# Attention layer in fp32r: the row maxima taken by pairs of heads, with two 64-row products in place of one 128-row product

## Chip, cores and metric

One Trainium2 chip, one core of it. The metric is the device time in microseconds (us) of one execution of the whole program, which has two layers. The change is in the first, the attention layer.

## What is computed

`x` is 16 images of 256 channels by 1024 positions, in float32. The first layer is group norm, q, k and v (a 768x256 product), softmax attention with 4 heads of 64 channels over the 1024 positions, an output projection, and a residual. The second layer (depthwise convolution, linear attention in windows, MLP) is not touched.

```
xn = group_norm(x, n_weight, n_bias)
qkv = jnp.einsum('oc,bcn->bon', qkv_w, xn_flat) + qkv_b[None, :, None]
q, k, v = (qkv[:, 0], qkv[:, 1], qkv[:, 2])
a = jax.nn.softmax(jnp.einsum('bhci,bhcj->bhij', q, k) * sc, axis=-1)
o = jnp.einsum('bhij,bhcj->bhci', a, v).reshape(B, Cc, N)
proj = jnp.einsum('oc,bcn->bon', p_w, o) + p_b[None, :, None]
return x + proj.reshape(B, Cc, H, W)
```

## The kernel before

Every float32 operand of a product is split in two fp32r parts, upper and lower (`qk_u` and `qk_l` for q and k, `p_u` and `p_l` for the probabilities, and so on), and each product is the sum of two or three products of parts.

**An image is 32 steps.** The work of the attention is laid out by `(h, j)`: head `h` of 0 to 3, tile `j` of 0 to 7 of 128 key positions. In each step the kernel does `scores` (lines 366 to 380: the transposed scores of 128 keys against 1024 queries, 4 matmuls of 512 columns), ScalarE takes the exponential into `p_f` (L525) and its upper part `p_u` (L530), GpSimd the lower part `p_l` (L815), and two steps later (`LAG`) `weigh` (lines 382 to 398, 6 matmuls of 512 columns) multiplies by the values and adds into `av`. `weigh` of tile 0 of a head comes at `j` = 2 of its steps, and waits until VectorE's `copy_out` (L671) has copied the head before out of `av`.

**Row maxima.** The scores have keys on the partitions, but softmax subtracts a maximum for each query. So `row_scores` (L343 to L353) computes each head's scores once more, roughly, with the queries on the partitions: rank `i` of 8 is 128 queries against 1024 keys, 2 matmuls of 512 columns over all 128 partitions. The 128 partitions hold the upper q twice against the upper and the lower k: `qry1` and `key1`, copies that DMAs have stacked (`stack1`, L232, 4 DMAs a head of 256 KB; `stack2`, L240, 2 more that only `scores` needs). VectorE reduces each rank to one negated maximum a row (`row_max`, L653). After 8 ranks `turn_max` (L364) turns `neg_max`, [128, 8], on TensorE, and `place_max` (L661) writes it into rows of `qry2`, where `scores` of the next head adds it.

**What sets the order.** Each engine has its own program. A table of constants says in which step a piece of work stands, and every engine walks the same steps: `MAX_AT` puts the ranks of head `h + 1` in `j` = 2, 2, 2, 3, 3, 4, 4, 5 of head `h`, `TURN_AT` its `turn_max` in `j` = 6, `V_AT` the values in (0, 0) and (0, 1), `QK_AT` the q and k of heads 2 and 3 (pair 1) in (0, 5) and (0, 7) and those of heads 0 and 1 of the next image (pair 0) in (2, 6) and (2, 7), `PROJ_AT` the projection in (1, 0), (1, 1), (3, 0), (3, 1). In a step TensorE does `scores`, the ranks, `turn_max`, `values`, `weigh`, then `qk`, `group` and `project`.

**Three PSUM slots.** All products but `av` go through 3 slots of [128, 1024] in strict turn, in the order of `products0`. A product waits until the reader of the third product before it has let its slot go: ScalarE's exponential for `scores`, VectorE's reduction for a rank, VectorE's `lower_qk` (L635, after ScalarE's `copy_qk`, L503) for q and k.

**SyncE's queue.** It issues all DMAs in program order: after `lower_qk` of pair 1, `stack1` of heads 2 and 3 (8 DMAs), `stack2` of head 2, then the store of the image before (`y`, L271), then the load of the next `x` and so on. ScalarE's `begin_y` (L571) in step (1, 3) overwrites `yt` and so waits for that store.

Of the kernel before, what the change touches and what calls it, by code (L numbers as in the profile page):

```python
# [6 lines left out]
P = 128  # L7
# [23 lines left out]
HEADS0 = 4  # L31


MAX_AT = (2, 2, 2, 3, 3, 4, 4, 5)
TURN_AT = 6
V_AT = ((0, 0), (0, 1))
QK_AT = {1: ((0, 5), (0, 7)), 0: ((2, 6), (2, 7))}
STATS_AT, GROUP_AT, AFFINE_AT = (1, 6), ((2, 0), (2, 1)), (2, 1)
NORM_AT = ((2, 2), (2, 3))
EMPTY_AT, RECIPROCAL_AT, OUT_AT = 1, 2, 5  # L40
# [4 lines left out]
def products0(first, last):  # L45

    order = []
    for h in range(HEADS0):
        for j in range(8):
            order.append(("scores", h, j))  # L50
            if not (last and h == 3):
                order += [("max", (h + 1) % HEADS0, i) for i in range(8) if MAX_AT[i] == j]
                if j == TURN_AT:
                    order.append(("maxT", (h + 1) % HEADS0))
            order += [("v", u) for u in range(2) if V_AT[u] == (h, j)]
            order += [("qk", 1, what) for what in range(2) if QK_AT[1][what] == (h, j)]
            if not last:
                order += [("group", second) for second in (False, True) if GROUP_AT[second] == (h, j)]
                order += [("qk", 0, what) for what in range(2) if QK_AT[0][what] == (h, j)]
            order += [("proj", 1, m) for m in range(2) if PROJ_AT[1][m] == (h, j)]  # L60
            if not first:
                order += [("proj", 0, m) for m in range(2) if PROJ_AT[0][m] == (h, j)]
    order.append(("pass", 0))
    return order
# [1 line left out]


HEAD_ORDER = ([("group", False), ("group", True), ("qk", 0, 0), ("qk", 0, 1)]
              + [("max", 0, i) for i in range(8)] + [("maxT", 0)])
TAIL_ORDER = [("proj", 0, 0), ("proj", 0, 1)]  # L70


# [38 lines left out]
def layer0(nc, x, vectors, qkv_wT, p_wT, y):  # L111
# [15 lines left out]
    with ExitStack() as ctx:  # L127
# [3 lines left out]
        def sem(name):  # L131
            return ctx.enter_context(nc.semaphore(name))
# [23 lines left out]
        qry1, qry2 = sb("qry1", [P, HEADS0, N], F32R), sb("qry2", [P, 2, N], F32R)  # L156
        v_on = sb("v_on", [P, JT, HEADS0 // 2, 3, HD], F32R)
        v_lo = sb("v_lo", [P, JT, HEADS0 // 2, 3, HD], F32R)
        neg_max = sb("neg_max", [P, JT])
        p_f = sb("p_f", [P, WHOLE_RING, N])  # L160
        p_u, p_l = sb("p_u", [P, RING, N], F32R), sb("p_l", [P, RING, N], F32R)
        ln_sum, rec = sb("ln_sum", [P, N]), sb("rec", [P, N])
# [35 lines left out]

        stacked1 = [sem(f"stacked1_{h}") for h in range(HEADS0)]
        stacked2 = [sem(f"stacked2_{h}") for h in range(HEADS0)]  # L200
        const_step, shift_made = sem("const_step"), sem("shift_made")
        stats_waited, waited = sem("stats_waited"), sem("waited")
        GN_OPS = 16

# [92 lines left out]
        def _(pe):  # L297
# [40 lines left out]
                                 [(qkv_u[:, k, 2 * C:], qkv_l[:, k, 2 * C:]) for k in range(CT)])  # L338
                mm.then_inc(to.full, 1)

            def row_scores(sl, b, h, i):


                if i == 0:
                    pe.wait_ge(stacked1[h % HEADS0], 4 * DMA * (b + h // HEADS0 + 1))
                to = sl["max", h % HEADS0, i]
                if needed(to.emptied):
                    pe.wait_ge(to.free, to.emptied)
                out = to.tile
                for n in halves:  # L350
                    mm = nc.tensor.matmul(out[:, n], qry1[:, h % HEADS0, i * P:(i + 1) * P], key1[:, h % HEADS0, n],  # L351
                                          start=True, stop=True)
                mm.then_inc(to.full, 1)  # L353

            def turn_max(sl, h):

                for i in range(5, 8):
                    it = sl["max", h, i]
                    pe.wait_ge(it.free, it.filled)
                to = sl["maxT", h]  # L360
                if needed(to.emptied):
                    pe.wait_ge(to.free, to.emptied)
                out = to.tile
                nc.tensor.transpose(out[0:JT, 0:P], neg_max[:], ident[:]).then_inc(to.full, 1)  # L364

            def scores(sl, b, h, j):

                s, jj = h % 2, slice(j * P, (j + 1) * P)
                if j == 0:
                    pe.wait_ge(stacked2[h], 2 * DMA * (b + 1))  # L370
                to = sl["scores", h, j]
                if needed(to.emptied):
                    pe.wait_ge(to.free, to.emptied)
# [55 lines left out]
            pe.wait_ge(weights_split, 4)  # L429
            qk(head_slots, 1, 0, 0)  # L430
            qk(head_slots, 1, 0, 1)
            for i in range(JT):
                row_scores(head_slots, 0, 0, i)
            turn_max(head_slots, 0)
            it = head_slots["maxT", 0]
            pe.wait_ge(it.free, it.filled)
            pe.wait_ge(bias_made, 1)
# [1 line left out]
            def image(b, sl, first=False, last=False):  # L439
                for h in range(HEADS0):  # L440
                    for j in range(JT):
                        scores(sl, b, h, j)
                        if not (last and h == 3):
                            for i in range(JT):
                                if MAX_AT[i] == j:
                                    row_scores(sl, b, h + 1, i)
                            if j == TURN_AT:
                                turn_max(sl, (h + 1) % HEADS0)
                        for u in range(2):
                            if V_AT[u] == (h, j):  # L450
                                values(sl, u)
                        if j >= LAG:
                            if h == 0 and j == LAG:
                                it = sl["v", 0]
                                pe.wait_ge(it.free, it.filled)
                                it = sl["v", 1]
                                pe.wait_ge(it.free, it.filled)
                            weigh(b, h, j - LAG)
                        elif h > 0:
                            weigh(b, h - 1, JT - LAG + j)  # L460
# [167 lines left out]
        def _(dve):  # L628
# [16 lines left out]
                nc.vector.tensor_tensor(values(v_lo, u), src[:].rearrange("p (j e d) -> p j e d", e=2, d=HD),  # L645
                                        values(v_on, u).bitcast(F32), ALU.subtract).then_inc(it.free, 1)

            def row_max(sl, h, i):

                it = sl["max", h, i]  # L650
                dve.wait_ge(it.full, it.filled)
                src = it.tile
                nc.vector.tensor_reduce(neg_max[:, i:i + 1], src[:], AX.X, ALU.max, negate=True).then_inc(it.free, 1)  # L653

            def place_max(sl, h):

# [98 lines left out]
            for i in range(JT):  # L755
                row_max(head_slots, 0, i)
            dve.wait_ge(consts_made, 1)
            dve.wait_ge(rows_made, 6)
            place_max(head_slots, 0)

            def image(b, sl, first=False, last=False):
                for h in range(HEADS0):
                    for j in range(JT):
                        if j == LAG and not (first and h == 0):
                            copy_out(4 * b + h, (h - 1) % HEADS0)
                        if not (last and h == 3):
                            for i in range(JT):
                                if MAX_AT[i] == j:
                                    row_max(sl, (h + 1) % HEADS0, i)
                            if j == TURN_AT:  # L770
                                place_max(sl, (h + 1) % HEADS0)
# [870 lines left out]
```

## Time and profile before

| | |
|---|---|
| time, median of 3 runs | 3130.14 us (3128.51 to 3141.73) |
| the profiled execution's own time | 3133.88 us |
| its span | 3132.2 us |
| mean granted TensorE clock | 0.946 |
| busy: TensorE, VectorE, ScalarE, GpSimd | 2710.1, 1945.4, 1973.8, 1948.2 us |
| VectorE's 512 reductions of ranks (L653) | 601.3 us |
| TensorE's 1024 matmuls of ranks (L351) | 311.0 us |

The profile gives the busy time of each engine, and for groups of instructions how long the engine sat idle before them and which instruction ended that. The end of a matmul is modelled, so neighbouring matmuls overlap in it, and the distance from one start to the next tells more than a duration. An image of the attention layer takes about 129.6 us, so 16 of them about two thirds of the span.

### The profile page before, as it was taken

The numbers are of one execution on the slowest core, as the hardware profiler recorded it, in microseconds if no ns is written. First come the engines' busy times: TensorE is split into PE (matmuls) and PEld (weight loads), VectorE is DVE, ScalarE is ACT, GpSimd is POOL, SyncE is SP. The second block draws the span as 40 slices with busy tenths as digits, with TensorE's granted clock in tenths as the row PEclk, the third lists the DMA queues.
The fourth block names the chain that finished last, engine by engine and source line by source line (L and its number), as shares of the span: only waits on it lengthen the run. The fifth ranks groups of instructions, "written<-read, shape, count | busy, mean of one in ns | idle before, by whom it ended". The sixth has DMA issues, their size and how long they took to land. (4 is left out here: it accounts for less than half of the span.)

```text
span 3132.2 us, 36803 instructions
## 1 busy us (share of the span) xinstructions
PE 2710.1 (87%) x12136; PEld 2150.5 (69%) x12136; DVE 1945.4 (62%) x2013; ACT 1973.8 (63%) x2136; POOL 1948.2 (62%) x810
## 2 busy tenths in 40 slices
PE   4999898998999989899898998985788788888787
PEld 3776676776767767677676776763567667667666
DVE  3555555555555555555545556434989999999983
ACT  3766666676666766666666666662666666666664
POOL 2767677676776767767677676774454644644643
PEclk8999999999999999999999999996889999999998
DMA  2232212322123221332213312122001011010000
GB/s 67 54 80 62 74 40 68 86 54 74 40 75 79 54 74 40 80 75 53 74 40 88 79 40 74 41 54 95 14 38 44 27 41 40 27 54 27 27 28 27
DMA packets 51777, 172.58 MB, mean 55 GB/s; under 512 B 7827, under 2 KB 10134, under 8 KB 51734
## 3 DMA queue, kind: packets, MB, share of 16 engines
q1 hardware_dynamic: 51734, 172.02, 20.7%
q8 instruction: 25, 0.41, 0.1%
q14 instruction: 18, 0.15, 0.0%
HBM read 37.77 MB, written 33.55 MB: 23 GB/s over the span
## 5 line engine op out<-in xcount | busy, mean ns | idle before, releaser
L815 POOL TENSOR_TENSOR p_l<-p_f,p_u 128x1024 fp32r<-128x1024 f32 x512 | 1226.4, 2402 | 608.0 <-ACT p_u L530 605.3
L525 ACT ACTIVATE p_f<-slot 128x1024 f32<-128x1024 f32 x512 | 524.3, 1024 | 462.1 <-PE slot L378 458.1
L653 DVE TENSOR_REDUCE neg_max<-slot 128x1 f32<-128x1024 f32 x512 | 601.3, 1219 | 261.7 <-PE slot L351 260.7
L530 ACT CAST p_u<-p_f 128x1024 fp32r<-128x1024 f32 x512 | 537.5, 1050 | 16.2
L1362 DVE SCALAR_TENSOR_TENSOR x<-y_pad,tap,x 128x1024 f32<-128x1024 f32 x256 | 448.8, 1807 | 7.8 <-ACT x L1209 7.7
L376 PE MATMUL slot<-qry,key 128*128 128x512 f32 x1024 | 342.1, 416 | 56.8 <-ACT p_f L525 50.0
L351 PE MATMUL slot<-key,qry 128*128 128x512 f32 x1024 | 311.0, 415 | 85.8 <-DMA key<-qk_l 56.2
L392 PE MATMUL av<-p_u,v_on 128*128 128x512 f32 x1024 | 335.4, 409 | 22.6 <-DVE o_n L671 22.6
L1554 POOL TENSOR_SCALAR q_w<-q_w 128x1024 f32<-128x1024 f32 x32 | 88.8, 2775 | 393.2 <-ACT q_w L1244 393.2
L397 PE MATMUL av<-p_l,v_on 128*128 128x512 f32 x1024 | 328.1, 402 | 2.2 <-POOL p_l L815 2.2
L378 PE MATMUL slot<-qry,key 128*128 128x512 f32 x1024 | 329.4, 403 | 0.0
L394 PE MATMUL av<-p_u,v_lo 128*128 128x512 f32 x1024 | 328.3, 402 | 0.0
L351 PEld LDWEIGHTS slot<-key,qry 128*128 128x128 f32 x1024 | 187.0, 194 | 174.9 <-DMA key<-qk_l 70.1
L376 PEld LDWEIGHTS slot<-qry,key 128*128 128x128 f32 x1024 | 193.4, 196 | 116.5 <-ACT p_f L525 61.0
L392 PEld LDWEIGHTS av<-p_u,v_on 128*128 128x128 f32 x1024 | 187.8, 193 | 76.3 <-issue 28.8
L378 PEld LDWEIGHTS slot<-qry,key 128*128 128x128 f32 x1024 | 200.5, 196 | 48.9
L397 PEld LDWEIGHTS av<-p_l,v_on 128*128 128x128 f32 x1024 | 196.0, 192 | 51.5 <-POOL p_l L815 3.6
L394 PEld LDWEIGHTS av<-p_u,v_lo 128*128 128x128 f32 x1024 | 197.3, 193 | 46.7
L635 DVE SCALAR_TENSOR_TENSOR qk_l<-slot,vecs,qk_u 128x1024 fp32r<-128x1024 f32 x64 | 82.2, 1284 | 210.5 <-ACT qk_u L503 210.0
L503 ACT ACTIVATE qk_u<-slot,vecs 128x1024 fp32r<-128x1024 f32 x64 | 71.6, 1118 | 150.4 <-PE slot L303 150.4
L645 DVE TENSOR_TENSOR v_lo<-slot,v_on 128x1024 fp32r<-128x1024 f32 x32 | 39.2, 1225 | 199.4 <-ACT v_on L513 199.4
L1076 PE MATMUL slot<-w_u,x_u 128*113 128x512 f32 (+2 forms) x288 | 123.2, 428 | 44.5 <-POOL x_l L1570 44.5
(171 smaller groups left out, 5062.5 us busy)
## 6 DMA issues: line engine op xcount, KB each, us to landing
qry<-qk_u SPq DMA_DIRECT2D x128, 256.0 KB, 4.8
key<-qk_u SPq DMA_DIRECT2D x128, 256.0 KB, 4.7
xt<-in_x SPq DMA_DIRECT2D x16, 1024.0 KB, 4.7
key<-qk_l SPq DMA_DIRECT2D x64, 256.0 KB, 5.0
qry<-qk_l SPq DMA_DIRECT2D x64, 256.0 KB, 4.6
layer_out<-yt SPq DMA_DIRECT2D x16, 1024.0 KB, 5.9
y_in<-layer_out SPq DMA_DIRECT2D x16, 1024.0 KB, 4.8
out<-res SPq DMA_DIRECT2D x16, 1024.0 KB, 4.0
```

The costliest lines, as they stand in the source:

```text
L351: mm = nc.tensor.matmul(out[:, n], qry1[:, h % HEADS0, i * P:(i + 1) * P], key1[:, h % HEADS0, n], start=True, stop=True)
L376: nc.tensor.matmul(out[:, n], key1[:, h, jj], qry1[:, h, n], start=True, stop=False)
L378: mm = nc.tensor.matmul(out[:, n], key2[:, s, jj], qry2[:, s, n], start=False, stop=True)
L392: nc.tensor.matmul(av[:, n], upper, p_u[:, r, n], start=(j == 0), stop=False)
L394: nc.tensor.matmul(av[:, n], lower, p_u[:, r, n], start=False, stop=False)
L397: mm = nc.tensor.matmul(av[:, n], upper, p_l[:, r, n], start=False, stop=(j == JT - 1))
L525: nc.scalar.activation(p_f[:, g % WHOLE_RING, :], src[:], ACT.Exp, scale=SCALE).then_inc(it.free, 1)
L530: nc.scalar.copy(p_u[:, g % RING, :], p_f[:, g % WHOLE_RING, :]).then_inc(p_u_ready, 1)
L653: nc.vector.tensor_reduce(neg_max[:, i:i + 1], src[:], AX.X, ALU.max, negate=True).then_inc(it.free, 1)
L815: nc.gpsimd.tensor_tensor(p_l[:, g % RING, :], p_f[:, g % WHOLE_RING, :], p_u[:, g % RING, :].bitcast(F32), ALU.subtract).then_inc(p_l_rea ...
L1076: mm = nc.tensor.matmul(o, l, r, start=(n == 0), stop=(n == len(terms) - 1))
L1362: nc.vector.scalar_tensor_tensor(out=image_view(x1[:, t, :]), in0=y_pad[:, t, dy:dy + SIDE, dx:dx + SIDE], scalar=tap[:, t, 3 * dy + dx:3 ...
```

## The change

The ranks no longer use the stacked copies. A rank now belongs to a pair of heads and not to one: 128 queries against 512 keys, for both heads of the pair at once. Its two matmuls have 64 rows each: head 0 of the pair stands in partitions 0 to 63 of `qk_u`, head 1 in 64 to 127 (`own(e)`), and they write the two halves of a slot. Only the upper q times the upper k is taken, and no lower k. There are 16 ranks a pair, so 32 an image as before, and VectorE's reduction of a slot now gives two numbers a row (`part_max`); `join_max` combines the two halves of the keys after the sixteenth rank. `copy_qk` waits for `max_made`, since `qk_u` is now read by the ranks. The ranks of pair 1 stand in steps (0, 6) to (1, 5), those of pair 0 of the next image in (2, 7) to (3, 5), and q and k of both pairs come one or two steps sooner. `scores` itself waits for `stacked1`.

```diff
-MAX_AT = (2, 2, 2, 3, 3, 4, 4, 5)
+MAX_AT = {1: spread((((0, 6), 1), ((0, 7), 2), ((1, 0), 2), ((1, 1), 2), ((1, 2), 2), ((1, 3), 2), ((1, 4), 3), ((1, 5), 2))),
+          0: spread((((2, 7), 1), ((3, 0), 2), ((3, 1), 2), ((3, 2), 3), ((3, 3), 3), ((3, 4), 3), ((3, 5), 2)))}
+RANKS = 16
-QK_AT = {1: ((0, 5), (0, 7)), 0: ((2, 6), (2, 7))}
+QK_AT = {1: ((0, 3), (0, 5)), 0: ((2, 5), (2, 6))}
...
-            def row_scores(sl, b, h, i):
+            def row_scores(sl, pairs, pair, i):
                 if i == 0:
-                    pe.wait_ge(stacked1[h % HEADS0], 4 * DMA * (b + h // HEADS0 + 1))
-                to = sl["max", h % HEADS0, i]
+                    pe.wait_ge(qk_u_ready, 2 * pairs)
+                to = sl["max", pair, i]
...
-                for n in halves:
-                    mm = nc.tensor.matmul(out[:, n], qry1[:, h % HEADS0, i * P:(i + 1) * P], key1[:, h % HEADS0, n],
+                queries, keys = slice(i // 2 * P, (i // 2 + 1) * P), halves[i % 2]
+                for e in range(2):
+                    mm = nc.tensor.matmul(out[:, halves[e]], qk_u[own(e), 0, queries], qk_u[own(e), 1, keys],
                                           start=True, stop=True)
...
-                for i in range(5, 8):
-                    it = sl["max", h, i]
-                    pe.wait_ge(it.free, it.filled)
+                pe.wait_ge(max_made, pairs)
...
             def scores(sl, b, h, j):
                 if j == 0:
+                    pe.wait_ge(stacked1[h], 4 * DMA * (b + 1))
                     pe.wait_ge(stacked2[h], 2 * DMA * (b + 1))
...
             def copy_qk(sl, pairs, pair, what):
+                if needed(pairs - 1):
+                    act.wait_ge(max_made, pairs - 1)
...
-                nc.vector.tensor_reduce(neg_max[:, i:i + 1], src[:], AX.X, ALU.max, negate=True).then_inc(it.free, 1)
+                nc.vector.tensor_reduce(part_max[:, i % 2, :, i // 2:i // 2 + 1],
+                                        src[:].rearrange("p (e n) -> p e n", e=2), AX.X, ALU.max,
+                                        negate=True).then_inc(it.free, 1)
+            def join_max(sl, pair):
...
+                nc.vector.tensor_reduce(neg_max[:].rearrange("p e i -> p (e i)"),
+                                        part_max[:].rearrange("p n e i -> p (e i) n"), AX.X, ALU.min).then_inc(max_made, 1)
```

How the order moves, at three places. TensorE in step (0, 2) of a middle image, before (L376 and L378 are `scores`, L351 the ranks, L392 to L397 `weigh`):

```order
L376 MATMUL slot<-qry,key 128x512 x2
L378 MATMUL slot<-qry,key 128x512 x2
L345 REGISTER_ALU
L351 MATMUL slot<-key,qry 128x512 x4
L348 REGISTER_ALU
L351 MATMUL slot<-key,qry 128x512 x2
L386 REGISTER_ALU
L390 ISA
L392 MATMUL av<-p_u,v_on 128x512 x2
L394 MATMUL av<-p_u,v_lo 128x512 x2
L397 MATMUL av<-p_l,v_on 128x512 x2
```

After the change nothing stands between `scores` and `weigh` in this step, nor in (2, 2). The ranks of pair 1 begin in (0, 6), where TensorE now has (L383 and L385 are `scores`, L359 the ranks, L370 `turn_max`, L399 to L404 `weigh`):

```order
L383 MATMUL slot<-qry,key 128x512 x2
L385 MATMUL slot<-qry,key 128x512 x2
L352 ISA
L355 REGISTER_ALU
L359 MATMUL slot<-qk_u 128x512 x2
L365 REGISTER_ALU
L370 MATMUL slot<-ident,neg_max 8x128
L397 REGISTER_ALU
L399 MATMUL av<-p_u,v_on 128x512 x2
L401 MATMUL av<-p_u,v_lo 128x512 x2
L404 MATMUL av<-p_l,v_on 128x512 x2
```

Before, this step had `scores`, `turn_max` and `weigh` only. VectorE from step (1, 0) to (1, 2), after the change (L701 adds a projection to `yt`, L690 is `copy_out`, L662 the reduction of a rank):

```order
L662 TENSOR_REDUCE part_max<-slot 128x2 x2
L701 TENSOR_TENSOR yt<-slot,yt 128x1024
L660 REGISTER_ALU
L662 TENSOR_REDUCE part_max<-slot 128x2 x2
L699 REGISTER_ALU
L701 TENSOR_TENSOR yt<-slot,yt 128x1024
L687 ISA
L689 REGISTER_ALU
L690 COPY o_n<-av 64x1024
L662 TENSOR_REDUCE part_max<-slot 128x2
```

Before, no rank stood in (1, 0) and (1, 1), and the first `copy_out` was followed by three ranks of the next head.

## Rows read from the trace of the kernel before

**Rows 1.** Page, busy time: us (share of the span) xinstructions

```profile
PE 2710.1 (87%) x12136; PEld 2150.5 (69%) x12136; DVE 1945.4 (62%) x2013; ACT 1973.8 (63%) x2136; POOL 1948.2 (62%) x810
```

**Rows 2.** Windows, TensorE, one image: from:to, us, PE busy, clock, DMA share, GB/s

```profile
959.73:975.40 15.67, 14.59 (x86) 1.00 0.15 33
975.40:996.13 20.73, 20.14 (x86) 1.00 0.00 0
996.13:1003.57 7.44, 7.44 (x33) 1.00 0.46 96
1003.57:1023.55 19.98, 15.15 (x57) 0.91 0.71 201
1023.55:1034.71 11.16, 10.02 (x46) 1.00 0.03 6
1034.71:1062.52 27.81, 25.91 (x103) 0.94 0.08 17
1062.52:1069.96 7.44, 7.44 (x33) 1.00 0.46 96
1069.96:1089.30 19.34, 17.93 (x78) 1.00 0.43 99
```

**Rows 3.** Waits of TensorE in that image: us, times, longest

```profile
PE slot L376 <- ACT p_f L525: 3.3, 1, 3.3
PE slot L351 <- DMA key<-qk_l: 2.9, 2, 1.5
PE av L392 <- DVE o_n L671: 1.4, 1, 1.4
...
PE slot L351 <- ACT p_f L525: 0.3, 1, 0.3
```

**Rows 4.** Timeline of TensorE, step (0, 2): start us, us, [idle before <-releaser]

```profile
970.04 0.63 PE L376 MATMUL slot<-qry,key 128*128 128x512 f32 x2
970.51 0.62 PE L378 MATMUL slot<-qry,key 128*128 128x512 f32 x2
...
973.97 0.65 PE L392 MATMUL av<-p_u,v_on 128*128 128x512 f32 x2
```

**Rows 5.** Timeline of VectorE, the same step

```profile
972.55 1.23 DVE L671 COPY o_n<-av 64x1024 f32<-64x1024 f32 x1
```

**Rows 6.** Groups by line in the same image: busy us, mean ns, idle before

```profile
L815 POOL TENSOR_TENSOR p_l<-p_f,p_u 128x1024 fp32r<-128x1024 f32 x33 | 79.1, 2402 | 36.8 <-ACT p_u L530 36.6
L653 DVE TENSOR_REDUCE neg_max<-slot 128x1 f32<-128x1024 f32 x32 | 37.6, 1219 | 16.1 <-PE slot L351 16.1
...
L525 ACT ACTIVATE p_f<-slot 128x1024 f32<-128x1024 f32 x32 | 32.8, 1024 | 27.6 <-PE slot L378 27.6
```

**Rows 7.** Groups by line over the whole span

```profile
L635 DVE SCALAR_TENSOR_TENSOR qk_l<-slot,vecs,qk_u 128x1024 fp32r<-128x1024 f32 x64 | 82.2, 1284 | 210.5 <-ACT qk_u L503 210.0
L503 ACT ACTIVATE qk_u<-slot,vecs 128x1024 fp32r<-128x1024 f32 x64 | 71.6, 1118 | 150.4 <-PE slot L303 150.4
```

**Rows 8.** Timeline of VectorE, step (1, 1): the projection added to `yt`

```profile
1003.84 1.23 DVE L682 TENSOR_TENSOR yt<-slot,yt 128x1024 f32<-128x1024 f32 x1 [2.56 <-PE slot L303]
```

**Rows 9.** Timeline of SyncE's queue: last stacking DMA, store of `y`

```profile
1008.59 1.09 SPq L240 DMA_DIRECT2D qry<-qk_l  x1
1010.13 0.40 SPq L271 DMA_DIRECT2D layer_out<-yt  x1
```

**Rows 10.** Timeline of ScalarE, step (1, 3): `begin_y`

```profile
1016.02 2.19 ACT L571 ACTIVATE yt<-xt,out_bias 128x1024 f32<-128x1024 f32 x2 [3.64 <-DMA layer_out<-yt]
```

**Rows 11.** Timeline of TensorE, step (1, 5)

```profile
1019.17 1.22 PE L376 MATMUL slot<-qry,key 128*128 128x512 f32 x2 [3.30 <-ACT p_f L525]
...
1022.62 0.63 PE L394 MATMUL av<-p_u,v_lo 128*128 128x512 f32 x2
```

**Rows 12.** Timeline of VectorE, step (2, 2)

```profile
1037.86 1.23 DVE L671 COPY o_n<-av 64x1024 f32<-64x1024 f32 x1
```

**Rows 13.** TensorE's rank instructions in that image: duration ns min/median/max

```profile
L351 PEld LDWEIGHTS slot<-key,qry x64: 186/188/331, 970.7 to 1082.9; 128*128 128x128 f32 x64
L351 PE MATMUL slot<-key,qry x64: 387/393/628, 971.0 to 1083.2; 128*128 128x512 f32 x64
```

More of the change, by code:

```diff
@@ L31, with spread @@
 HEADS0 = 4
-MAX_AT = (2, 2, 2, 3, 3, 4, 4, 5)
+def spread(counts):
+    return [at for at, count in counts for _ in range(count)]
+MAX_AT = {1: spread((((0, 6), 1), ((0, 7), 2), ((1, 0), 2), ((1, 1), 2), ((1, 2), 2), ((1, 3), 2), ((1, 4), 3), ((1, 5), 2))),
+          0: spread((((2, 7), 1), ((3, 0), 2), ((3, 1), 2), ((3, 2), 3), ((3, 3), 3), ((3, 4), 3), ((3, 5), 2)))}
+RANKS = 16
 TURN_AT = 6
 V_AT = ((0, 0), (0, 1))
-QK_AT = {1: ((0, 5), (0, 7)), 0: ((2, 6), (2, 7))}
+QK_AT = {1: ((0, 3), (0, 5)), 0: ((2, 5), (2, 6))}
 STATS_AT, GROUP_AT, AFFINE_AT = (1, 6), ((2, 0), (2, 1)), (2, 1)
@@ L50, in products0 @@
             order.append(("scores", h, j))
[L51 to L54, printed above, removed]
+            order += [("max", pair, i) for pair in range(2) for i in range(RANKS)
+                      if MAX_AT[pair][i] == (h, j) and not (last and pair == 0)]
+            if j == TURN_AT and not (last and h == 3):
+                order.append(("maxT", (h + 1) % HEADS0))
             order += [("v", u) for u in range(2) if V_AT[u] == (h, j)]
@@ L68 @@
 HEAD_ORDER = ([("group", False), ("group", True), ("qk", 0, 0), ("qk", 0, 1)]
-              + [("max", 0, i) for i in range(8)] + [("maxT", 0)])
+              + [("max", 0, i) for i in range(RANKS)] + [("maxT", 0)])
 TAIL_ORDER = [("proj", 0, 0), ("proj", 0, 1)]
@@ L158, in layer0 @@
         v_lo = sb("v_lo", [P, JT, HEADS0 // 2, 3, HD], F32R)
-        neg_max = sb("neg_max", [P, JT])
+        part_max, neg_max = sb("part_max", [P, 2, 2, JT]), sb("neg_max", [P, 2, JT])
         p_f = sb("p_f", [P, WHOLE_RING, N])
@@ L200, in layer0 @@
         stacked2 = [sem(f"stacked2_{h}") for h in range(HEADS0)]
-        const_step, shift_made = sem("const_step"), sem("shift_made")
+        const_step, shift_made, max_made = sem("const_step"), sem("shift_made"), sem("max_made")
         stats_waited, waited = sem("stats_waited"), sem("waited")
@@ L349, in row_scores, with turn_max @@
                 out = to.tile
-                for n in halves:
-                    mm = nc.tensor.matmul(out[:, n], qry1[:, h % HEADS0, i * P:(i + 1) * P], key1[:, h % HEADS0, n],
+                queries, keys = slice(i // 2 * P, (i // 2 + 1) * P), halves[i % 2]
+                for e in range(2):
+                    mm = nc.tensor.matmul(out[:, halves[e]], qk_u[own(e), 0, queries], qk_u[own(e), 1, keys],
                                           start=True, stop=True)
                 mm.then_inc(to.full, 1)
-            def turn_max(sl, h):
-                for i in range(5, 8):
-                    it = sl["max", h, i]
-                    pe.wait_ge(it.free, it.filled)
+            def turn_max(sl, pairs, h):
+                pe.wait_ge(max_made, pairs)
                 to = sl["maxT", h]
@@ L363, in turn_max @@
                 out = to.tile
-                nc.tensor.transpose(out[0:JT, 0:P], neg_max[:], ident[:]).then_inc(to.full, 1)
+                nc.tensor.transpose(out[0:JT, 0:P], neg_max[:, h % 2, :], ident[:]).then_inc(to.full, 1)
             def scores(sl, b, h, j):
@@ L431, in _ @@
             qk(head_slots, 1, 0, 1)
-            for i in range(JT):
-                row_scores(head_slots, 0, 0, i)
-            turn_max(head_slots, 0)
+            for i in range(RANKS):
+                row_scores(head_slots, 1, 0, i)
+            turn_max(head_slots, 1, 0)
             it = head_slots["maxT", 0]
@@ L442, in image @@
                         scores(sl, b, h, j)
[L443 to L448, printed above, removed]
+                        for pair in (0, 1):
+                            for i in range(RANKS):
+                                if MAX_AT[pair][i] == (h, j) and not (last and pair == 0):
+                                    row_scores(sl, 2 * b + 3 - pair, pair, i)
+                        if j == TURN_AT and not (last and h == 3):
+                            turn_max(sl, 2 * b + 1 + (h + 1) // 2, (h + 1) % HEADS0)
                         for u in range(2):
@@ L646, in lower_v, with row_max @@
                                         values(v_on, u).bitcast(F32), ALU.subtract).then_inc(it.free, 1)
-            def row_max(sl, h, i):
-                it = sl["max", h, i]
+            def row_max(sl, pair, i):
+                it = sl["max", pair, i]
                 dve.wait_ge(it.full, it.filled)
                 src = it.tile
-                nc.vector.tensor_reduce(neg_max[:, i:i + 1], src[:], AX.X, ALU.max, negate=True).then_inc(it.free, 1)
+                nc.vector.tensor_reduce(part_max[:, i % 2, :, i // 2:i // 2 + 1],
+                                        src[:].rearrange("p (e n) -> p e n", e=2), AX.X, ALU.max,
+                                        negate=True).then_inc(it.free, 1)
+            def join_max(sl, pair):
+                for i in range(RANKS - SLOTS, RANKS):
+                    it = sl["max", pair, i]
+                    dve.wait_ge(it.free, it.filled)
+                nc.vector.tensor_reduce(neg_max[:].rearrange("p e i -> p (e i)"),
+                                        part_max[:].rearrange("p n e i -> p (e i) n"), AX.X, ALU.min).then_inc(max_made, 1)
             def place_max(sl, h):
@@ L754, in _ @@
             lower_qk(head_slots, 1, 0, 1)
-            for i in range(JT):
+            for i in range(RANKS):
                 row_max(head_slots, 0, i)
+            join_max(head_slots, 0)
             dve.wait_ge(consts_made, 1)
@@ L765, in image @@
                             copy_out(4 * b + h, (h - 1) % HEADS0)
[L766 to L771, printed above, removed]
+                        for pair in (0, 1):
+                            for i in range(RANKS):
+                                if MAX_AT[pair][i] == (h, j) and not (last and pair == 0):
+                                    row_max(sl, pair, i)
+                        if j == TURN_AT and not (last and h == 3):
+                            if h % 2:
+                                join_max(sl, (h + 1) // 2 % 2)
+                            place_max(sl, (h + 1) % HEADS0)
                         for u in range(2):
```

## The prediction, made before the run

> **What bounds the kernel now.** The busy row [rows 1] puts TensorE at 87% and no other engine over 63%, so I asked what TensorE does and waits for in one image of the attention layer. The stage windows [rows 2] cut one image, 129.57 us, at the steps that matter: (0,0) to (0,2), (0,3) to (0,7), (1,0) and (1,1), (1,2) to (1,5), (1,6) to (2,1), (2,2) to (2,7), (3,0) and (3,1), (3,2) to (3,7). In (1,0)/(1,1) and (3,0)/(3,1) TensorE is busy all the time. In the rest it waits, longest for ScalarE's exponential, then for the stacking DMAs ahead of the first rank, then for `copy_out` [rows 3]. Starts of successive matmuls are 0.47 us apart for two [rows 4], so I take 0.232 us for one of 512 columns: 0.93 for `scores`, 1.39 for `weigh`, 0.46 for a rank, 2.78 for the 12 matmuls of q or k, 1.39 for the 6 of a projection. By that an image holds 64 x 0.232 = 14.8 us of ranks. If each pair of 64-row matmuls took the time of one, 7.4 us of it would go. The question is how much of that lies on the path.
>
> **The price of a rank, unknown from this trace.** No row shows a 64-row matmul. A rank's pair costs between 0.232 us (both at once) and 0.464 (one after the other). Each change between 128-row and 64-row work costs from nothing to s = 0.35 us: the tail of a matmul behind its pitch, 0.393 - 0.232 = 0.16, plus a weight load of 0.188 that isn't hidden [rows 13]. I walk the steps first with 0.232 and s = 0.
>
> **The walk, step by step.**
> (0,0) to (0,2), 15.67 us now. The ranks of (0,2) go. But `weigh` waits for `copy_out`, which ends at 972.55 + 1.23 = 973.78 [rows 5], and `weigh` starts at 973.97 already now [rows 4]. VectorE's work ahead of it isn't touched. So the three ranks filled a hole: `scores` ends at 971.0, TensorE idles 3.0 us, and the stretch takes 15.5. Gain 0.2, not 1.4.
> (0,3) to (0,7), 20.73 now: 5.1 (with q) + 2.3 + 5.1 (with k) + step (0,6) + 2.8. In (0,6) the rank waits for `copy_qk`, 1.12 us [rows 7] and some 0.3 us of handing over, 0.5 us beyond `scores`; `turn_max` then needs the slot of k, let go after L635, 1.28 us more [rows 7]: it stands 2.8 us behind the end of k, so the step takes 4.3. Together 19.6.
> (1,0), (1,1), 7.44 now: four ranks come in, 4 x 0.232 = 0.9, so 8.4.
> (1,2) to (1,5), 19.98 now. Let E be the end of (1,1). Now the 3.3 us wait [rows 3, 11] comes of a chain: the store of `y` is ready when VectorE's addition ends, E + 1.5 [rows 8], but SyncE is still issuing stacking DMAs and issues it 5 us later, at 1010.13 [rows 9]; it lands 5.9 us on, when `begin_y` starts [rows 10]. With q and k two steps sooner these DMAs are out by then, and the store goes at E + 1.5. It lands at E + 7.5, `begin_y` ends at E + 9.8, the exponential of (1,4) (1.02 us [rows 6]) at E + 10.8. What waits for that is now the third rank of (1,4), whose slot is that of its own step's `scores`: it goes at E + 11.0, `weigh` ends at E + 12.6, and (1,5) takes 2.8. TensorE still waits there 3 us, after which the clock falls, as it does now: 8 matmuls took 1022.62 - 1019.17 = 3.45 us where 1.86 would do, 1.6 lost (clock 0.91) [rows 2, 11]. E + 17.0, a gain of 3.0. All that was saved on ranks before the third of (1,4) is waited away.
> (1,6) to (2,1): unchanged, 11.1. The join of 32 numbers is covered by `weigh`.
> (2,2) to (2,7), 27.81 now. Again the ranks of (2,2) stood in a hole: `copy_out` ends at 1039.09 [rows 12], 4.4 us into the step, `weigh` can't start sooner, and the clock falls as it does now (clock 0.94) [rows 2]. From there ScalarE's and GpSimd's normalising sets the step of q at (2,5). Counted with 2.40 us for each GpSimd pass [rows 6], q starts at 15.5, k ends at 23.5, the rank of (2,7) waits 0.5, end at 26.5.
> (3,0), (3,1), 7.44 now: four ranks, and 0.3 waiting for `p_l`: 8.7.
> (3,2) to (3,7), 19.34 now. The DMA wait of 1.5 goes [rows 3], but 11 ranks stand where 8 did. In a step with three ranks the third takes the slot of that step's `scores` and waits for the exponential, which already costs 0.3 [rows 3]: 0.93 + 1.4 + 0.23 + 1.39 = 3.9 us, whatever a rank costs, against VectorE's 3 x 1.22 [rows 6]. `copy_out` delays the first such step to 4.3. 4.3 + 3.9 + 3.9 + 2.9 + 3.0 (`turn_max` waits 0.5 for the join) + 2.3 = 20.3.
> Sum: 15.5 + 19.6 + 8.4 + 17.0 + 11.1 + 26.5 + 8.7 + 20.3 = 127.1 us. The 3.0 us hole of (0,2) is near the 3.3 after which the clock fell and far from the 1.5 after which it didn't [rows 2, 3]; I add half of another 1.6. **127.9 us** with the cheapest rank.
>
> **What the ranks add.** Of 30 changes of form an image (15 groups of ranks), I count 20 that aren't covered: two each in (0,7), (1,0), (1,1), (1,5), (3,0), (3,1), (3,5), one each in (0,6), (1,4), (2,7), (3,2), (3,3), (3,4). For s I take the tail alone, 0.16: the pipeline must run empty of 128-row work, while a load can be under way. 3.2 us, so 131.1 us an image, 1.5 more than now. Over 15 images, 23 us. The head of the program has 8 more ranks, at VectorE's 1.22 us [rows 6] 10 us, but its first rank no longer waits for stacking DMAs, and the last image has 8 ranks fewer; I count these at nothing, with 10 us either way in the range. On the profiled execution's 3133.9 that is 3157; its own time is 3.7 over the median of the runs, so 3153.
>
> A page speaks of such a change too: by the Trainium skill (TensorEngine Tiling (Array Packing), Key Properties), "Changing tiling mode (not just tile) drains the TensorE". No run here shows it yet; it would make s a cost, as I take it from the row, and speaks against this change.
>
> **Rivals.**
> *The pairs run together and the changes are free* (s = 0): 127.9 us, 25 us less than now, 3105. If the clock falls neither at (0,2) nor at (1,4), another 2.4 us an image, 3069. For it: loads of 0.188 us hide behind matmuls every 0.232 [rows 4, 13]. Against: these forms don't alternate anywhere in the trace. The Trainium skill (TensorE: Matmul & The Clock Gate, Part 3: Packing small matmuls) has matmuls in different row groups running at once, 3.07 times faster for four of 32 rows; that rule alone leads to this case, and no run here shows it yet. Chance 0.28.
> *The pairs run one after the other*, so the change doesn't do what it is made for, and the changes of form are free: 20 ranks that nothing covers, 20 x 0.232 = 4.6 us, 132.5 us, 44 more: 3174. The trace can't exclude it. Chance 0.18.
> *Each change of form costs tail and load*, s = 0.35: 127.9 + 7.0 = 134.9 us, 80 more: 3210. This mechanism decides the sign from s = (129.6 - 127.9)/20 = 0.085 us on. Chance 0.10.
> *Something else*, such as the store of `y` still late, or a smaller hole at (0,2): 0.10.
> The forecast, paired ranks with s around 0.16, has the rest: 0.34.
>
> **How the numbers follow.** Under about 0.5%, 16 us, a measurement can't tell a change of this kernel. The first rival gives faster 0.24, same 0.04; the forecast, with s from 0.07 to 0.25, faster 0.03, same 0.09, slower 0.22; the second rival same 0.05, slower 0.13; the third slower 0.10; the rest 0.05 each to faster and same. Faster 0.32, same 0.23, slower 0.45. The range reaches from 3080, the first rival with most of its clock gain, to 3205, the third nearly whole. With both signs likely, the forecast's own range is 3135 to 3180.
>
> **What would show it.** Right: a wait of about 3 us of `weigh` for `o_n` in (0,2) and in (2,2); the DMA wait ahead of ranks gone; the store of `y` issued within 2 us of the addition; the third rank of (1,4) waiting for the exponential; (1,0) and (3,0) longer than 3.72 us. The price of ranks is read in (0,7) and (1,0): from the first rank's start to the first of `weigh`, two ranks take 0.46 us if they pair up freely, 0.93 one after the other, and what stands over that is the changes. Wrong: if that stretch is 0.5 us and TensorE doesn't wait at (0,2), the time falls to 3080; if the first rank stands waiting in (0,6) or (2,7) by more than 1 us, `copy_qk` is later than I have it.

## The result and the profile after

The changed kernel takes 3177.22 us (median of 4 runs, 3175.2 to 3179.51), the kernel before beside it 3130.5 us. The ratio is 1.0142, with a 95% interval of [1.0117, 1.0167]: slower, by 47 us, twice the 23 us that the prediction gave (3153 against 3130). The profiled execution has a span of 3173.4 us and a mean granted clock of 0.943.

The busy row of the profile after, which answers to [rows 1]:

```profile
PE 2711.7 (85%) x12136; PEld 2041.8 (64%) x12136; DVE 1945.1 (61%) x2045; ACT 1969.6 (62%) x2136; POOL 1942.6 (61%) x810
```

The matmuls are as many as before and VectorE does 32 joins more. The stage windows answer to [rows 2]. They are cut at the same steps, for two images in a row, since images now alternate (from:to, us, PE busy, granted clock, DMA share, GB/s):

```profile
983.57:999.33 15.76, 12.90 (x79) 1.00 0.15 33
999.33:1020.10 20.77, 19.22 (x82) 1.00 0.20 41
1020.10:1029.55 9.45, 9.41 (x41) 1.00 0.59 136
1029.55:1045.22 15.67, 13.55 (x59) 1.00 0.50 165
1045.22:1056.66 11.44, 10.30 (x46) 1.00 0.02 4
1056.66:1084.50 27.84, 22.67 (x90) 0.94 0.08 17
1084.50:1093.96 9.46, 9.42 (x41) 1.00 0.94 206
1093.96:1114.86 20.90, 19.77 (x85) 1.00 0.13 32
...
1114.86:1131.70 16.84, 13.98 (x79) 0.93 0.14 31
1131.70:1152.94 21.24, 19.68 (x82) 0.98 0.19 41
1152.94:1162.40 9.46, 9.42 (x41) 1.00 0.59 135
1162.40:1179.62 17.22, 15.09 (x60) 0.90 0.46 150
...
1191.06:1219.50 28.44, 23.66 (x89) 0.88 0.08 17
```

The first image takes 131.3 us, the second 135.0 (its three other stretches are as in the first), 133.1 on average against 129.6 before. 3.5 us in each of 15 images is an estimate of 52 us; the measured medians lie 47 apart.

| stretch | before | predicted, with the changes of form | after, mean of two |
|---|---|---|---|
| (0,0) to (0,2) | 15.7 | 16.3 | 16.3 |
| (0,3) to (0,7) | 20.7 | 20.1 | 21.0 |
| (1,0), (1,1) | 7.4 | 9.0 | 9.5 |
| (1,2) to (1,5) | 20.0 | 17.5 | 16.4 |
| (1,6) to (2,1) | 11.2 | 11.1 | 11.4 |
| (2,2) to (2,7) | 27.8 | 26.7 | 28.1 |
| (3,0), (3,1) | 7.4 | 9.3 | 9.5 |
| (3,2) to (3,7) | 19.3 | 21.1 | 20.9 |

(The middle column is the prediction's walk, with 0.16 us added for each of its 20 uncovered changes of form and the half fall of the clock added at (0,2).)

The waits of TensorE over the whole span answer to [rows 3]: us, times, longest.

```profile
PE av L399 <- DVE o_n L690: 106.7, 48, 3.4
...
PE slot L359 <- ACT p_f L534: 33.9, 46, 1.4
PE slot L310 <- POOL xn_l L855: 23.0, 16, 10.8
...
PE slot L359 <- ACT qk_u L512: 13.4, 32, 1.2
```

Before, the same row for `copy_out` was this:

```profile
PE av L392 <- DVE o_n L671: 22.6, 16, 1.6
```

In the attention layer `copy_out` is now what TensorE waits for most: three times an image, at (0,2), (1,2) and (2,2), where it was once, at (2,2). No wait for stacking DMAs is left between the images. Step (0,2) on TensorE and on VectorE, which answers to [rows 4, 5]:

```profile
994.35 0.63 PE L385 MATMUL slot<-qry,key 128*128 128x512 f32 x2
997.84 0.72 PE L399 MATMUL av<-p_u,v_on 128*128 128x512 f32 x2 [2.86 <-DVE o_n L690]
```

```profile
995.22 1.23 DVE L654 TENSOR_TENSOR v_lo<-slot,v_on 128x1024 fp32r<-128x1024 f32 x1 [5.26 <-ACT v_on L522]
996.48 1.23 DVE L690 COPY o_n<-av 64x1024 f32<-64x1024 f32 x1
```

`weigh` starts when the copy ends, as before, only that TensorE now idles where it did three ranks. At the third rank of (1,4), and at (2,2), it waits like this:

```profile
1040.09 0.50 PE L359 MATMUL slot<-qk_u 64*128 64x512 f32 x2 [1.41 <-ACT p_f L534]
...
1061.24 1.21 PE L399 MATMUL av<-p_u,v_on 128*128 128x512 f32 x2 [3.40 <-DVE o_n L690]
```

And the price of ranks, in step (1,0) of the same image on TensorE:

```profile
1020.56 0.63 PE L385 MATMUL slot<-qry,key 128*128 128x512 f32 x2
1021.12 0.73 PE L359 MATMUL slot<-qk_u 64*128 64x512 f32 x4
1021.78 0.73 PE L399 MATMUL av<-p_u,v_on 128*128 128x512 f32 x2
1022.35 0.40 PE L401 MATMUL av<-p_u,v_lo 128*128 128x512 f32 x1
```

From 1020.56 to 1022.35, in 1.79 us, start two matmuls of `scores`, four of 64 rows (two ranks) and two of `weigh`. The four matmuls of `scores` and `weigh`, at 0.232 us each, make 0.93. The rest, 0.86, is what two paired ranks cost in these surroundings. Two ranks of 128 rows, at the same 0.232 us a matmul, would cost 0.93. SyncE's queue, which answers to [rows 9], issues the last stacking DMA at 1028.85 and the store of `y` at 1031.27, at once after the addition that ends at 1030.97, and ScalarE's `begin_y` shows no wait for it any more [rows 10]:

```profile
1036.95 2.19 ACT L580 ACTIVATE yt<-xt,out_bias 128x1024 f32<-128x1024 f32 x2
```

### The profile page after: what moved, and what is told of

It is laid out like the page before. It is cut to its first block and busy times, and to the rows that moved or that the text cites. A ratio compares the mean times of both kernels' runs of the same rounds, so it can differ in the third digit from the quotient of the medians.

```text
span 3173.4 us, 36853 instructions
## 1 busy us (share of the span) xinstructions
PE 2711.7 (85%) x12136; PEld 2041.8 (64%) x12136; DVE 1945.1 (61%) x2045; ACT 1969.6 (62%) x2136; POOL 1942.6 (61%) x810
## 5 line engine op out<-in xcount | busy, mean ns | idle before, releaser
L662 DVE TENSOR_REDUCE part_max<-slot 128x2 f32<-128x1024 f32 x512 | 599.1, 1217 | 125.7 <-PE slot L359 123.4
L539 ACT CAST p_u<-p_f 128x1024 fp32r<-128x1024 f32 x512 | 537.5, 1050 | 16.3
L399 PE MATMUL av<-p_u,v_on 128*128 128x512 f32 x1024 | 368.3, 442 | 108.2 <-DVE o_n L690 106.7
L383 PE MATMUL slot<-qry,key 128*128 128x512 f32 x1024 | 333.7, 408 | 4.6 <-DVE qry L680 4.6
L404 PE MATMUL av<-p_l,v_on 128*128 128x512 f32 x1024 | 334.8, 409 | 1.7 <-POOL p_l L837 1.7
L401 PE MATMUL av<-p_u,v_lo 128*128 128x512 f32 x1024 | 335.0, 409 | 0.0
L385 PE MATMUL slot<-qry,key 128*128 128x512 f32 x1024 | 327.0, 401 | 0.0
L399 PEld LDWEIGHTS av<-p_u,v_on 128*128 128x128 f32 x1024 | 171.9, 194 | 205.7 <-issue 172.5
L359 PE MATMUL slot<-qk_u 64*128 64x512 f32 x1024 | 228.3, 480 | 61.8 <-ACT p_f L534 33.9
L404 PEld LDWEIGHTS av<-p_l,v_on 128*128 128x128 f32 x1024 | 200.4, 196 | 52.7 <-POOL p_l L837 3.3
L383 PEld LDWEIGHTS slot<-qry,key 128*128 128x128 f32 x1024 | 198.5, 197 | 51.9 <-DVE qry L680 5.3
L385 PEld LDWEIGHTS slot<-qry,key 128*128 128x128 f32 x1024 | 198.9, 194 | 46.8
L359 PEld LDWEIGHTS slot<-qk_u 64*128 64x128 f32 x1024 | 88.4, 186 | 206.6 <-issue 91.8
```

The costliest lines, as they stand in the source:

```text
L359: mm = nc.tensor.matmul(out[:, halves[e]], qk_u[own(e), 0, queries], qk_u[own(e), 1, keys], start=True, stop=True)
L399: nc.tensor.matmul(av[:, n], upper, p_u[:, r, n], start=(j == 0), stop=False)
L401: nc.tensor.matmul(av[:, n], lower, p_u[:, r, n], start=False, stop=False)
L404: mm = nc.tensor.matmul(av[:, n], upper, p_l[:, r, n], start=False, stop=(j == JT - 1))
L539: nc.scalar.copy(p_u[:, g % RING, :], p_f[:, g % WHOLE_RING, :]).then_inc(p_u_ready, 1)
L662: nc.vector.tensor_reduce(part_max[:, i % 2, :, i // 2:i // 2 + 1], src[:].rearrange("p (e n) -> p e n", e=2), AX.X, ALU.max, negate=True) ...
```

## Experiments

Eight more kernels were run. Each ratio is to the kernel before, run beside it.

**Placement or form? `ranks_128_rows`.** The changed kernel with products of 128 rows in its ranks, which leaves the true row maxima out:

```diff
-mm = nc.tensor.matmul(out[:, halves[e]], qk_u[own(e), 0, queries], qk_u[own(e), 1, keys],
+mm = nc.tensor.matmul(out[:, halves[e]], qk_u[:, 0, queries], qk_u[:, 1, keys],
```

> The changed kernel with each rank's two 64-row products replaced by two 128-row products of the same tiles (the sum over both heads, so the row maxima belong to no head: the kernel leaves the true row maxima out). Placement, waits and counts stay those of the change. It tells the form of the products from their placement. Theory A (the loss comes of the placement: holes at (0,2) and (2,2) that ranks filled before, and pairing that is paid back by changes of form, 0.86 us for a group of two ranks in the trace of after against 0.93 for 128 rows): within 10 us of the changed kernel (3177), so 3170 to 3190. Rival B (the changes of form are what made the change slower): the time falls to the 3130 of the kernel before or under it. Rival C (pairing saves nearly half of the ranks' time on the path): it rises by 40 us or more, to 3220.

Measured 3180.85 us, ratio 1.0147 [1.0126, 1.0168], within 4 us of the changed kernel. Rivals B and C fall: the form of the products is worth next to nothing here, and the loss lies in the rest of the change, which is above all where the ranks stand. Step (1,0) takes 4.63 us; with 64-row pairs it takes 4.58.

```profile
1020.79:1025.42 4.63, 4.63 (x22) 1.00 1.02 231
```

That the whole times agree so well is in part chance. With 128 rows the clock falls at (0,2) in every image and at (1,4) in none; with 64 rows it falls in every second image at both. (0,0) to (0,2) takes 17.0 us here against 16.3, (1,2) to (1,5) 15.7 against 16.4, and these differences cancel.

**Do the pairs run at once? `ranks_same_rows`.**

```diff
-mm = nc.tensor.matmul(out[:, halves[e]], qk_u[own(e), 0, queries], qk_u[own(e), 1, keys],
+mm = nc.tensor.matmul(out[:, halves[e]], qk_u[own(0), 0, queries], qk_u[own(0), 1, keys],
```

> The changed kernel with both 64-row products of a rank taken from partitions 0 to 63 (head 0 of the pair twice; the true row maxima of heads 1 and 3 are left out). Same forms, same number of changes of form, but the two can't sit in different halves of the array. Theory A (in the changed kernel the two products of a rank run at once, and two ranks of four products take 0.66 us from the first to weigh): here two ranks take 0.46 us more, 1.1 in all, step (1,0) 5.0 us where it is 4.58, and with some 16 ranks an image that nothing covers 3 to 4 us more an image: 3220 to 3245. Rival B (they run one after another in the changed kernel as well, and the short distance is an effect of the records): within 15 us of 3177.

Measured 3225.53 us, ratio 1.0296 [1.0279, 1.0313], 48 us over the changed kernel, as theory A had it. In the changed kernel the pairs do run at once. The same step (1,0) on TensorE has its four products from 1046.29 to 1047.42, 1.13 us where the changed kernel has 0.66:

```profile
1045.74 0.62 PE L385 MATMUL slot<-qry,key 128*128 128x512 f32 x2
1046.29 1.20 PE L359 MATMUL slot<-qk_u 64*128 64x512 f32 x4
1047.42 0.74 PE L399 MATMUL av<-p_u,v_on 128*128 128x512 f32 x2
```

The step takes 5.06 us, 0.48 more, which is about two matmuls (0.46). This kernel leaves out the true row maxima of heads 1 and 3, and so does the next.

**What does a change of form cost? `ranks_mixed_rows`.** The first product of a rank has 64 rows, the second 128:

```diff
-mm = nc.tensor.matmul(out[:, halves[e]], qk_u[own(e), 0, queries], qk_u[own(e), 1, keys],
+rows = own(0) if e == 0 else slice(0, P)
+mm = nc.tensor.matmul(out[:, halves[e]], qk_u[rows, 0, queries], qk_u[rows, 1, keys],
```

> The changed kernel with the first product of each rank of 64 rows and the second of all 128 rows (the sum over both heads; the true row maxima of heads 1 and 3 are left out). A group of two ranks then holds four changes of form where the change has two, and no pair runs at once. Theory A (each change of form costs 0.1 to 0.2 us): two ranks take 0.93 + 4 x 0.1 to 0.2, so 1.3 to 1.7 us, step (1,0) 5.0 to 5.4 us; 3225 to 3270. Rival B (changes of form are free, and the 0.4 us over 0.46 in a group of the change belongs to pairing): 0.93 us, step (1,0) 4.6, and the time of the kernel with 128-row ranks, 3181.

Measured 3289.79 us, ratio 1.0505 [1.0481, 1.0529]. Rival B falls; the time lies 20 us over theory A's range. Step (1,0) takes 5.43 us, as expected.

```profile
1075.88 0.62 PE L386 MATMUL slot<-qry,key 128*128 128x512 f32 x2
1076.43 1.78 PE L360 MATMUL slot<-qk_u 64*128 64x512 f32 x4
1078.05 0.63 PE L400 MATMUL av<-p_u,v_on 128*128 128x512 f32 x2
```

The four kernels agree on one price. Without ranks the step is 16 matmuls, 3.71 us. Two ranks add 0.93 with 128 rows (4.63 measured); 0.93 and two changes with the same rows (5.06, so 0.21 each); 0.93 and four changes with mixed ones (5.43, so 0.20 each); 0.46 and two changes in the changed kernel (4.58, so 0.20 each). Each group goes in and comes back, so 0.20 is the mean of the two ways; what either costs alone is not shown. Pairing saves 0.46 us in a group of two ranks and two changes of form take 0.41 of it back.

**The part of the change that helps, alone: `before_qk_early`.**

```diff
-QK_AT = {1: ((0, 5), (0, 7)), 0: ((2, 6), (2, 7))}
+QK_AT = {1: ((0, 3), (0, 5)), 0: ((2, 5), (2, 6))}
```

> The kernel before with one part of the change alone: q and k of both pairs one or two steps sooner, QK_AT = {1: ((0, 3), (0, 5)), 0: ((2, 5), (2, 6))}. Theory A (the wait of 3.3 us at (1,5) comes of a store of y that is issued behind ten stacking DMAs, and the two waits of 1.5 us ahead of the first ranks of heads 2 and 0 come of the same DMAs): begin_y no longer waits, both DMA waits go, 3 to 5 us less an image, so 3050 to 3085. Rival B (these transfers are late for another reason, such as their own landing time): within 15 us of 3130.

Measured 3058.35 us, ratio 0.9758 [0.9736, 0.9781]: theory A holds. The image falls from 129.7 to 124.6 us. Some 1.1 us of that lies in (2,2) to (2,7), where the clock no longer falls; theory A had not named this part. Of the waits for DMAs ahead of ranks only the one at the head of the program is left:

```profile
PE slot L351 <- DMA key<-qk_l: 9.5, 1, 9.5
```

SyncE issues the eight DMAs of `stack1` for pair 1 from 1087.15 to 1095.33, while TensorE goes from (0,7) to (1,1), so they are out before the addition to `yt` is done. The store of `y` then stands alone, after 2 us without an issue:

```profile
1097.00 0.46 SPq L240 DMA_DIRECT2D key<-qk_u  x1
1097.50 0.60 SPq L240 DMA_DIRECT2D qry<-qk_l  x1
1099.99 0.40 SPq L271 DMA_DIRECT2D layer_out<-yt  x1
```

So this one edit is worth 75 us, and the rest of the change costs 119 (3177 against 3058).

**Are there holes at (0,2) and (2,2)? `before_no_ranks_j2`.** The kernel before, with the ranks moved out of `j` = 2:

```diff
-MAX_AT = (2, 2, 2, 3, 3, 4, 4, 5)
+MAX_AT = (3, 3, 3, 4, 4, 4, 5, 5)
```

> The kernel before with its three ranks of j = 2 moved out, MAX_AT = (3, 3, 3, 4, 4, 4, 5, 5), nothing else. Theory A (the ranks at (0,2) and (2,2) lie in a hole that VectorE's copy_out sets, and cost nothing there): TensorE waits 2.9 to 3.2 us for copy_out at (0,2) and (2,2), each of these steps keeps its length and the steps behind get 1.4 us longer, 2 to 3 us more an image; the DMA waits of 1.5 us at (1,2) and (3,2) turn into a wait for copy_out of 1.3. So 3155 to 3180. Rival B (no such hole; a rank costs the same anywhere): within 10 us of 3130.

Measured 3272.73 us, ratio 1.0449 [1.0426, 1.0471]. The holes are there, close to the size expected: waits for `copy_out` of 2.77 us at (0,2) and of 3.29 at (2,2), where 2.9 to 3.2 was said. The step (0,2) shown here takes 6.58 us without its ranks and 5.35 with them in the kernel before, since the clock falls behind the wait; the next image has 6.18. So the three ranks cost nothing there. Step (0,2) on TensorE, with the matmuls at half the pace behind the wait:

```profile
1026.97 0.62 PE L378 MATMUL slot<-qry,key 128*128 128x512 f32 x2
1030.37 1.21 PE L392 MATMUL av<-p_u,v_on 128*128 128x512 f32 x2 [2.77 <-DVE o_n L671]
1031.38 1.05 PE L394 MATMUL av<-p_u,v_lo 128*128 128x512 f32 x2
```

But the loss is 140 us and not 25 to 50. The waits over the span tell why:

```profile
PE av L392 <- DVE o_n L671: 143.3, 63, 3.3
PE slot L351 <- ACT p_f L525: 100.1, 112, 5.2
```

I had left out what the prediction itself says of a step with three ranks: the third waits for the exponential of its own step. There are now two such steps a head, each 4.25 us where a step with two ranks takes 3.25 to 3.39, and in (1,4) the third rank stands behind `begin_y` for 4.8 us. How the 140 us divide between these waits and the falls of the clock is not shown.

**Closing the holes: `after_copy_early`.** VectorE's order changed, nothing else:

```diff
-                        if j == LAG and not (first and h == 0):
-                            copy_out(4 * b + h, (h - 1) % HEADS0)
...
+                        if j == 1 and h != 2 and not (first and h == 0):
+                            copy_out(4 * b + h, (h - 1) % HEADS0)
                         for u in range(2):
                             if V_AT[u] == (h, j):
                                 lower_v(sl, b, u)
...
                                 group_var(sl, b + 2)
+                        if (h, j) == (2, 1):
+                            copy_out(4 * b + h, (h - 1) % HEADS0)
+                        if not last:
                             if (h, j) == AFFINE_AT:
                                 group_affine(b + 2)
```

> The changed kernel with VectorE's copy_out one place sooner in its order: at j = 1 ahead of lower_v and of the projection, and at (2,1) between the group variance and the group's scale and shift, instead of at the head of j = 2. Theory A (the holes at (0,2) and (2,2) are copy_out standing behind lower_v and behind the group norm's chain): the wait at (0,2) falls from 2.9 to 1.7 us and that at (2,2) from 3.4 to under 1, of which the wait for xn_l at (2,5) takes half back; with fewer falls of the clock 3 to 5 us less an image: 3100 to 3135. Rival B (weigh waits there for the probabilities or for ln_sum as well): within 15 us of 3177.

Measured 3130.59 us, ratio to the kernel before 0.999 [0.9978, 1.0002], 47 us under the changed kernel: theory A. At (2,2) the wait is 0.75 us (3.40 in the changed kernel), though the clock still falls behind it. At (0,2) it is 1.94, now for `lower_v`, VectorE's pass that makes the lower part of the values. The wait for `xn_l` at (2,5) grows from 1.06 to 1.59:

```profile
1037.48 0.62 PE L385 MATMUL slot<-qry,key 128*128 128x512 f32 x2
1038.85 1.02 PE L399 MATMUL av<-p_u,v_on 128*128 128x512 f32 x2 [0.75 <-DVE o_n L690]
```

**A version that beats both: `before_qk_copy_early`.** The kernel before with the two edits above, its ranks by heads and from the stacked copies.

> The kernel before with q and k sooner (as before_qk_early, 3058) and copy_out one place sooner as in after_copy_early, in all four heads. Theory A: at (2,2) the wait of 1.4 us for copy_out and the fall of the clock behind it go, at (1,2) and (3,2) half a us each; at (0,2) copy_out now stands ahead of lower_v, for which the ranks there wait, so 0 to 1 us is given back. 2 to 4 us less an image: 3000 to 3030. Rival B (the wait for xn_l at (2,5) takes all of it): within 15 us of 3058.

Measured 3007.26 us, ratio 0.9611 [0.9589, 0.9634], an image of 121.8 us. Step (2,2), the third rank and then `weigh` without a wait and at full pace:

```profile
1102.69 0.73 PE L351 MATMUL slot<-key,qry 128*128 128x512 f32 x2 [0.28 <-ACT p_f L525]
1103.26 0.63 PE L392 MATMUL av<-p_u,v_on 128*128 128x512 f32 x2
1103.73 0.63 PE L394 MATMUL av<-p_u,v_lo 128*128 128x512 f32 x2
```

With the same two edits the ranks by pairs take 3130.6 and the ranks by heads 3007.3, so the pairs with their placement cost 123 us. `copy_out` sooner gave 51 us with the ranks by heads (3058 to 3007) and 47 with the ranks by pairs (3177 to 3131), so it doesn't narrow the gap between the two, which was 119 us without it. Where the gap lies is seen stretch by stretch, in means over twelve images of each kernel:

| stretch | ranks, by heads | us | ranks, by pairs | us |
|---|---|---|---|---|
| (0,0) to (0,2) | 3 | 15.6 | 0 | 15.3 |
| (0,3) to (0,7) | 5 | 21.4 | 3 | 21.4 |
| (1,0), (1,1) | 0 | 8.8 | 4 | 9.5 |
| (1,2) to (1,5) | 8 | 13.5 | 9 | 14.9 |
| (1,6) to (2,1) | 0 | 11.2 | 0 | 11.4 |
| (2,2) to (2,7) | 8 | 25.6 | 1 | 27.1 |
| (3,0), (3,1) | 0 | 7.5 | 4 | 9.5 |
| (3,2) to (3,7) | 8 | 18.3 | 11 | 20.9 |
| image | 32 | 121.8 | 32 | 129.9 |

The stretches with fewer ranks get next to nothing for them: (0,0) to (0,7) has five ranks fewer and is 0.4 us shorter, (2,2) to (2,7) has seven fewer and is 1.5 us longer, with the clock falling in it. The stretches with more ranks pay for them, and more than half of the gap is in (3,0) to (3,7), with 15 ranks for 8. There (3,3) and (3,4) now have a third rank and take 4.2 us each instead of 3.25. (3,2) to (3,7) in one image by heads, then in one by pairs:

```profile
1011.62:1029.90 18.28, 18.21 (x79) 1.00 0.32 73
...
1072.50:1093.37 20.87, 19.50 (x85) 1.00 0.13 33
```

**`before_qk_copy123`.** The same, with `copy_out` at (0,2) left in its place.

> As before_qk_copy_early, but with copy_out at (0,2) left where it was, behind lower_v, because the ranks of (0,2) wait for lower_v and cover copy_out. Theory A: 0 to 1 us an image better than that one, 2995 to 3025. Rival B (order at (0,2) makes no difference): within 5 us of it.

Measured 3022.08 us, ratio 0.9647 [0.9628, 0.9666], so 15 us worse, against the expectation. An image is 0.7 us longer, some 10 us of the 15, and that is in one place: step (0,2) is nearly the same in both (5.36 and 5.33 us), but (0,3) takes 6.7 us here and 6.0 there, and shows a wait of 0.39 for a reduction (`neg_max`) that is missing there. That VectorE gets to the ranks of (0,2) sooner when `copy_out` is already behind it fits this; I have not shown it by itself.

## Why the prediction was right, and what it mis-sized

**Slower, by placement.** The walk had the sign and the mechanism: ranks that stood in holes of VectorE's making leave them, and stand in steps that had been full. The two full stretches (1,0), (1,1) and (3,0), (3,1) go from 7.4 to 9.5 us each (9.0 and 9.3 said), while (0,0) to (0,2) and (2,2) to (2,7) gain nothing for the ranks they lost. `before_no_ranks_j2` shows the holes in the old kernel, `after_copy_early` shows who makes them, and the table of the two kernels with `copy_out` early shows what the new places cost. The forecast of 3153 us was still 24 too low: its image of 131.1 us measured 133.1.

**(1,2) to (1,5), the one gain.** The chain through SyncE's queue was right (`before_qk_early`). With E again the end of (1,1), the store goes out 0.3 us after the addition, `begin_y` starts at E + 7.4 with no wait, the third rank of (1,4) at E + 10.5 (E + 11.0 said), `weigh` ends at E + 12.5 (12.6 said). That `begin_y` starts so close to the E + 7.5 of the prediction is luck: the prediction let it wait for a landing 5.9 us after the issue, but the store now lands after 4.1 us, before E + 6, and `begin_y` stands behind ScalarE's own `p_u` of (1,3), whose 1.05 us begin at E + 6.4. TensorE waits 1.4 us at the third rank and not 3, since paired ranks and the wait at (1,2) cost more ahead of it. The fall of the clock comes there in every second image, so the stretch takes 15.7 or 17.2 us, 1.1 less on average than said.

**The price of a rank.** That pairs run at once was right, so the rival with 3174, nearest to the measured time, is near by luck: its reason is wrong. For a change of form I took the tail, 0.16 us, and it is 0.20: over the 20 changes that the prediction counts, 0.8 of the 2.0 us an image that it fell short. The Trainium skill (TensorEngine Tiling (Array Packing), Key Properties) says that a change of tiling mode drains TensorE. That a change costs something the four times of step (1,0) bear out, at 0.20 us each. This is 0.04 over the tail and 0.15 under tail and load; what the 0.04 is, no run shows.

**Terms too small.** (0,3) to (0,7) took 0.9 us more than said and (2,2) to (2,7) 1.4 (the higher price of the changes is at most 0.1 of that). In the second, q starts 15.7 us into the stretch (15.5 said), but I had left out `turn_max` and the wait of k for the slot of q in (2,6), 0.35 us, and the clock falls longer than before in every second image (0.88). In the first, the second rank of (0,7) waits 0.2 us for the slot that `place_max` holds and starts 0.68 us after the first, where 0.23 was said; and (0,3) runs at a fallen clock in every second image. I had given these two stretches one wait each too few.

Two more terms were put at nothing. In (1,1) and (3,1) the second rank takes the slot that the addition to `yt` (L701) has to leave, so (1,1) takes 4.87 us where (1,0) takes 4.58; the 0.3 us that the prediction gave (3,0) and (3,1) for `p_l` didn't come, so that stretch came out nearly right for the wrong reason. And the join isn't covered by `weigh`: `turn_max` in (1,6) waits for it, and the step takes 2.79 us where it took 2.44.

```profile
1026.23 0.18 PEld L359 LDWEIGHTS slot<-qk_u 64*128 64x128 f32 x2 [0.35 <-DVE yt L701]
```

**The clock.** The prediction added half a fall at (0,2) because 3.0 us is near the 3.3 after which the clock fell and far from the 1.5 after which it didn't. Its own rows speak against that reading: at (2,2) the kernel before waits 1.40 us and half pace follows. The half fall at (0,2) came about, in every second image, but in these runs the length of the wait alone doesn't decide it, as the last section shows.

**The rivals.** "Free changes" fails on the 0.20 us: by the prediction's own estimate of the turning point, 0.085, that decides the sign. "One after another" fails on `ranks_same_rows`. "Tail and load" is too dear by 0.15 us a change.

## What to carry to other kernels

Before work is moved or made cheaper, ask what its place costs: ranks in front of a wait cost nothing, and in a step where TensorE never waits they cost their full time. Here such a step takes 3.71 us without ranks, 4.63 with two ranks of 128 rows and 4.58 with two as pairs of 64. Two 64-row products in different halves of the partitions run at once, but going to them from 128-row work and back took 0.41 us here. So a group of four products gains 0.05 us, and only longer groups could gain more (an estimate: no longer group without a wait in it was run). Look first for waits that an order makes (a copy behind a chain of small instructions, a store behind ten DMA issues): two such edits gave 4% without touching the arithmetic.

## What I had not expected

The clock falls after short waits, and not each time. In step (1,4) of the changed kernel TensorE waits 1.41 us in one image and its stretch shows a granted clock of 1.00; in the next it waits 1.43 us and the stretch shows 0.90. Likewise at (0,2), where a wait of 2.86 us is followed by full pace in one image and by half pace in the next. So successive images take 131.3 and 135.0 us with the same waits. With 128-row ranks in the same places all images from the third on take 133.1 us. The wait of 1.43 us with the matmul behind it, where 0.63 to 0.74 is full pace:

```profile
1172.93 0.50 PE L359 MATMUL slot<-qk_u 64*128 64x512 f32 x2 [1.43 <-ACT p_f L534]
1173.36 0.98 PE L399 MATMUL av<-p_u,v_on 128*128 128x512 f32 x2
```

The same holds between kernels. At (2,2) TensorE waits 1.40 us in the kernel before and half pace follows, and 1.39 us in `before_qk_early`, where full pace follows:

```profile
1039.21 0.97 PE L392 MATMUL av<-p_u,v_on 128*128 128x512 f32 x2 [1.40 <-DVE o_n L671]
...
1003.32 0.73 PE L392 MATMUL av<-p_u,v_on 128*128 128x512 f32 x2 [1.39 <-DVE o_n L671]
1003.89 0.63 PE L394 MATMUL av<-p_u,v_lo 128*128 128x512 f32 x2
```
